# Cross-attention scores made with keys in rows, kept in an on-chip ring, with running maxima on VectorE and sums on GpSimd

### What does this kernel compute?

```python
def xattn(x, memory, mask, ...):            # x (2,128,512), memory (2,2048,512)
    q = split_heads(x @ wq.T + bq) / np.sqrt(HEAD_DIM)
    k = split_heads(memory @ wk.T + bk)
    v = split_heads(memory @ wv.T + bv)
    logit = jnp.einsum('bhqd,bhkd->bhqk', q, k)
    logit = jnp.where(mask[:, None, None, :], -jnp.inf, logit)
    out = jnp.einsum('bhqk,bhkd->bhqd', jax.nn.softmax(logit, axis=-1), v)
    return merge_heads(out) @ wo.T + bo

x = x + xattn(layernorm(x), ctx, mask, ...)
x = x + causal_self_attention(layernorm(x), ...)   # 128 tokens, 16 heads
x = x + moe_ffn(layernorm(x), ...)                 # 8 experts, top 2, and a shared one
```

### Which lines change?

Scores are made once, with 128 keys in rows and the 128 queries of four heads in columns (one `T` group is four such steps, 128x2048 in the four banks of `S`). ScalarE copies a group into a ring of 24 steps (`pt`). VectorE keeps a running maximum over the 16 key tiles of a block of four heads (`mx`), which is turned (`X`), reduced, and spread back to all rows (`M`); VectorE subtracts it from the ring in place, ScalarE takes the exponential in place, GpSimd adds up the sums in `acc`, and TensorE multiplies with V straight from the ring. The split context of a whole batch stays in memory and serves both head halves. K chunks of the next stage fill the second half of a stage. In the last stage the first batch's output projection, normalisation and self-attention projections are put between the steps, and TensorE makes the last block's sums.

```diff
+STEPS = OC * KT
+GROUP = BANK // T
+GROUPS = STEPS // GROUP
+PR = 24
...
+        LAST = [("oproj", 0), ("ln_sums", 0), ("T", 6), ("P", 1), ("B", 3), ("T", 7), ("P", 2), ("ln_root", 0), ("ln_rows", 0),
+                ("xT", 0), ("P", 3), ("sq", 0), ("X", 1), ("sk", 0), ("M", 1), ("B", 4), ("sv", 0), ("B", 5), ("P", 4), ("B", 6),
+                ("P", 5), ("B", 7), ("P", 6), ("P", 7), ("den", 0), ("sums", 3)]
...
         def order(s):
+            out = []
             if s == 0:
+                out += [("K", (0, 0)), ("C", 3), ("x", 0), ("K", (0, 1)), ("C", 4), ("q", 0), ("K", (0, 2)), ("C", 5), ("q", 1),
+                        ("K", (0, 3)), ("C", 6), ("mask", 0), ("K", (0, 4)), ("C", 7), ("K", (0, 5)), ("K", (0, 6)), ("K", (0, 7))]
+            before = {0: [("Pb", 6)], 1: [("Pb", 7)], 2: [("sums", s - 1)]} if s > 0 else {}
+            behind = {4: [("X", 0)], 5: [("M", 0), ("B", 0)], 6: [("B", 1)], 7: [("P", 0), ("B", 2)]}
+            for n in range(NCH):
+                out += [("T", n)] * (n < 6) + [("V", n)] + before.get(n, []) + behind.get(n, [])
...
+            if s + 1 == STAGES:
+                return out + LAST
+            behind = {0: [("T", 6), ("P", 1), ("B", 3)], 1: [("T", 7), ("P", 2)], 2: [("P", 3)], 3: [("X", 1)], 4: [("M", 1), ("B", 4)],
+                      5: [("B", 5)], 6: [("P", 4), ("B", 6)], 7: [("P", 5), ("B", 7)]}
+            for n in range(NCH):
+                out += [("K", (s + 1, n))] + behind[n]
+            return out
...
 # sync: the loads behind the last values
+            sp.wait_ge(bank_mm, turn["V", (STAGES - 1, NCH - 1)] + 1)
             sp.dma_start(x1[:, :, :], x.rearrange("b t d -> t b d")).then_inc(x1_in, 16)
...
 # gpsimd
+            def sum_step(s, t):
+                o, kt = t // KT, t % KT
+                if kt == 0:
...
+                    i = nc.gpsimd.tensor_copy(acc[:, o, :], pt[:, place(s, t), :])
+                else:
+                    pool.wait_ge(step_sum, sums_before(s, t))
+                    i = nc.gpsimd.tensor_tensor(acc[:, o, :], acc[:, o, :], pt[:, place(s, t), :], ALU.add)
+                i.then_inc(step_sum, 1)
...
 # tensor
+            def group_scores(s, g):
...
+                if s + g > 0:
+                    pe.wait_ge(group_out, s * GROUPS + g)
+                wait_turn(pe, "K", s, g % BLOCK_GROUPS * 2 + 1)
+                for t in range(g * GROUP, (g + 1) * GROUP):
...
+                    for h in range(HPC):
+                        rows = slice(h * HD, (h + 1) * HD)
+                        mm = nc.tensor.matmul(S[:, h, at:at + T], kT[rows, o, kt * P:(kt + 1) * P],
+                                              q_all[rows, oc, cols], start=True, stop=True)
+                mm.then_inc(group_mm, 1)
+            def turn_maxima(s, o):
+                pe.wait_ge(step_max, s * STEPS + (o + 1) * KT)
...
+                    mm = nc.tensor.transpose(turn_bank("X", s, o)[:, h * T:(h + 1) * T], mx[:, o, h * T:(h + 1) * T], ident[:, :])
...
 # scalar
+            def scores_out(s, g):
+                act.wait_ge(group_mm, s * GROUPS + g + 1)
+                last = s * STEPS + (g + 1) * GROUP - PR
+                if last > 0:
+                    act.wait_ge(step_pv, last)
+                    act.wait_ge(step_sum, last)
...
+                nc.scalar.copy(group_place(s, g).rearrange("p k (h t) -> p k h t", h=HPC),
+                               S[:, :, :].rearrange("p h (k t) -> p k h t", k=GROUP)).then_inc(group_out, 1)
+            def group_exps(s, g):
+                act.wait_ge(step_sub, s * STEPS + (g + 1) * GROUP)
+                at = group_place(s, g).rearrange("p k f -> p (k f)")
+                nc.scalar.activation(at, at, ACT.Exp).then_inc(group_exp, 1)
...
 # vector
+            def maximum(s, t):
+                o, kt = t // KT, t % KT
+                at, mask_col = pt[:, place(s, t), :], mask_cols[:, s // 2, kt:kt + 1]
...
+                    dve.wait_ge(step_max, s * STEPS + t)
+                    i = nc.vector.scalar_tensor_tensor(mx[:, o, :], at, mask_col, mx[:, o, :], ALU.add, ALU.max)
...
+            def subtract(s, t):
...
+                at = pt[:, place(s, t), :]
+                nc.vector.scalar_tensor_tensor(at, at, mask_cols[:, s // 2, kt:kt + 1], nm_rep[:, :], ALU.add, ALU.add).then_inc(step_sub, 1)
```

More of the change, by code:

```diff
@@ L143, in perceiver_kernel @@
[L143 to L158, removed]
@@ L178, in perceiver_kernel @@
         e_hi1 = sb("e_hi1", [P, 3, IC, D], F32R, late)
+        g_hi = sb("g_hi", [P, 2, FC, TOK], F32R, late)
+        g_lo = sb("g_lo", [P, 2, FC, TOK], F32R, late)
+        x1 = sb("x1", [P, B, D], F32, late)
+        rb_x = sb("rb_x", [P, D], F32, late)
+        rb_a = sb("rb_a", [P, D], F32, late)
         rb_v = sb("rb_v", [P, D], F32, late)
@@ L254, in perceiver_kernel @@
-        o_normed, o_summed, fold_made, fold_mm, a_done = (
-            sem(n) for n in ("o_normed", "o_summed", "fold_made", "fold_mm", "a_done"))
+        q_mm, q_made = sem("q_mm"), sem("q_made")
+        wraw_in = [[sem(f"wraw_in_{k}{h}") for h in range(2)] for k in "kv"]
+        w_made = [[sem(f"w_made_{k}{h}") for h in range(2)] for k in "kv"]
+        w_hi_act, w_hi_pool = sem("w_hi_act"), sem("w_hi_pool")
+        craw_in = [sem(f"craw_in_{n}") for n in range(CR)]
+        c_hi_made = sem("c_hi_made")
@@ L287, in order @@
             if s == 0:
[L289 to L295, removed]
[3 rows of a table removed]
[L299 to L328, removed]
@@ new lines, in order, with turn_bank, wait_turn, sum_on_tensor @@
+            for n in range(NCH):
+                out += [("K", (s + 1, n))] + behind[n]
+            return out
+        turns = [(what, n if what == "K" else (s, n)) for s in range(STAGES) for what, n in order(s) if what in ("K", "V", "X", "M")]
+        turn = {key: i for i, key in enumerate(turns)}
+        def turn_bank(what, s, n):
+            return TP[:, turn[what, (s, n)] % TB, :]
+        def wait_turn(eng, what, s, n):
+            eng.wait_ge(bank_out, turn[what, (s, n)] + 1)
+        def sum_on_tensor(s, t):
+            return s == STAGES - 1 and t >= KT
@@ L410, in store_queries @@
-            def store_queries():
-                sp.wait_ge(q_lo_out, 2)
-                for n, part in enumerate((q_hi, q_lo)):
-                    sp.dma_start(q_dram[n], part).then_inc(q_stored, 16)
-            def stage(s):
-                if s > 0:
-                    sp.wait_ge(s_mm, UNITS * s)
-                    load_queries(sp, s)
-                    if s % 2 == 0:
-                        load_mask(sp, s // 2)
-                for what, n in order(s):
-                    if what == "K" and n % 2:
-                        stack_keys(s, n)
-                        if s == 0 and n == 1:
-                            store_queries()
@@ L427, in _ @@
-            first()
-            for s in range(STAGES):
-                stage(s)
-            sp.wait_ge(v_mm, STAGES * NCH)
-            sp.dma_start(wo_x[:, :, :], xwT[3]).then_inc(late_w[0], 16)
+                sp.dma_start(mask_tiles, mask_dram.rearrange("b (k p) -> (b k) p", p=P)).then_inc(mask_tiles_in, 16)
+            first()
+            for n in range(4, NCH + CR):
+                load_chunk(n)
+                if n == 6:
+                    for kind in range(2):
+                        sp.dma_start(wraw[:, kind, 1], xwT[1 + kind][:, :, HW:2 * HW]).then_inc(wraw_in[kind][1], 16)
@@ L434, in _ @@
+            for n in range(NCH + CR, B * NCH):
+                load_chunk(n)
+            sp.wait_ge(bank_mm, turn["V", (STAGES - 1, NCH - 1)] + 1)
             sp.dma_start(x1[:, :, :], x.rearrange("b t d -> t b d")).then_inc(x1_in, 16)
@@ L545, in _ @@
-            constants()
-            folding()
+                    if what == "C" and (n % 2 or n >= NCH):
+                        pool.wait_ge(c_hi_made, n)
+                        rest_c(n)
+                    elif what == "W":
+                        split_w(n)
+                    elif what == "B" and not sum_on_tensor(s, n * GROUP):
+                        pool.wait_ge(group_exp, s * GROUPS + n + 1)
+                        for t in range(n * GROUP, (n + 1) * GROUP):
+                            sum_step(s, t)
@@ L547, in _ @@
+            nc.gpsimd.memset(ident[:, :], 0.0).then_inc(consts, 1)
+            nc.gpsimd.memset(epsc[:, :], EPS).then_inc(consts, 1)
+            pool.wait_ge(consts, 2)
+            nc.gpsimd.affine_select(out=ident[:, :], in_=ident[:, :], compare_op=ALU.not_equal, fill=1.0,
+                                    base=0, pattern=[[-1, P]], channel_multiplier=1).then_inc(consts, 1)
+            nc.gpsimd.memset(ones[:, :], 1.0).then_inc(consts, 1)
             mask_row()
-            for c in range(1, CS):
-                pool.wait_ge(c_hi_made, act_splits(0, c))
-                rest_c(0, c)
+            pool.wait_ge(c_hi_made, 1)
@@ L618, in project_q, with wait_bank @@
                 mm.then_inc(q_mm, 1)
+            def wait_bank(what, s, n):
```

(260 more changed lines are left out.)

603 lines of the change are left out of this document (190 added, 413 removed), and 3 rows, old and new, of the table out.

### What does the profiler show before the change?

The page is one execution under the profiler, slowest core; times in us unless marked ns, Lnnn a source line. Parts: engine busy times, 40 slices in busy tenths (PEclk is TensorE's granted clock), DMA queues, the critical chain, the costliest instruction groups (busy, mean ns, idle before and its releaser), DMA issues.

```text
span 563.8 us, 11691 instructions
## 1 busy us (share of the span) xinstructions
PE 543.1 (96%) x4772; PEld 488.8 (87%) x4772; DVE 355.0 (63%) x529; ACT 264.4 (47%) x463; POOL 85.8 (15%) x91
## 2 busy tenths in 40 slices
PE   7999899999999999999999999999799999999997
PEld 6999878999978999879999876784698999999996
DVE  6545777456685547584657575467566776676643
ACT  3215567123586134683224683565545555446521
POOL 4400561000742001822000002122000000000000
PEclk8999999999999999999999999999899999999999
DMA  8689923297822497722386893040426455546200
GB/s 299 192 229 236 241 73 103 77 223 194 219 77 72 111 246 183 172 79 66 81 219 141 230 410 141 2 151 1 141 88 220 150 178 196 209 163 223 74 1 37
DMA packets 34633, 86.64 MB, mean 154 GB/s; under 512 B 5373, under 2 KB 12541, under 8 KB 30344
## 3 DMA queue, kind: packets, MB, share of 16 engines
q1 hardware_dynamic: 25322, 66.18, 39.9%
q10 hardware_dynamic: 9264, 19.79, 11.5%
HBM read 59.20 MB, written 1.59 MB: 108 GB/s over the span
## 4 chain that ended last, share of the span: by engine, by line
PE 83%; DVE 6%; DMA 3%; issue 3%; ACT 3%; SPq 1%; ACTq 1%; DVEq 0%
PE TP L577 31%; PE O L577 11%; PE TP L709 10%; PE S L577 9%; PE O L724 6%; PE S L683 5%; PE TP L583 3%; PE S L583 2%; DVE nmx L1224 2%; SPq L407 1%; PE S L848 1%; PE O L583 1%; DMA wraw<-xwT 1%; ACT c_hi L978 1%; DMA craw<-ctxT 1%
## 5 line engine op out<-in xcount | busy, mean ns | idle before, releaser
L1022 ACT ACTIVATE prob<-S,nmx 128x1024 f32<-128x1024 f32 x64 | 71.7, 1120 | 39.0 <-DVE nmx L1224 37.5
L1224 DVE TENSOR_REDUCE nmx<-S 128x1 f32<-128x1024 f32 x64 | 77.9, 1217 | 13.3 <-PE S L683 13.3
L577 PE MATMUL TP<-c_hi,w_hi 128*128 128x256 f32 x256 | 75.4, 295 | 4.8 <-DVE c_lo L1179 2.4
L577 PE MATMUL TP<-c_hi,w_lo 128*128 128x256 f32 x256 | 73.2, 286 | 0.0
L577 PE MATMUL TP<-c_lo,w_hi 128*128 128x256 f32 x256 | 73.1, 286 | 0.0
L709 PE MATMUL TP<-ident,prob 128*128 128x128 f32 x512 | 66.7, 276 | 0.0
L709 PEld LDWEIGHTS TP<-ident,prob 128*128 128x128 f32 x512 | 57.1, 140 | 9.0 <-issue 4.8
L1334 DVE TENSOR_TENSOR e_lo<-eraw,e_hi 128x2048 fp32r<-128x2048 f32 x27 | 61.7, 2285 | 3.8 <-ACT e_hi L1074 3.7
L577 PE MATMUL TP<-x_hi,e_hi 128*128 128x256 f32 x216 | 61.8, 286 | 1.4 <-DVE x_lo L1376 1.4
L1268 DVE COPY pt<-TP 128x512 f32<-128x512 f32 x64 | 43.8, 685 | 30.6 <-PE TP L709 30.1
L577 PE MATMUL TP<-x_lo,e_hi 128*128 128x256 f32 x216 | 61.5, 285 | 0.0
(11 more groups left out here) (178 smaller groups left out, 1187.8 us busy)
## 6 DMA issues: line engine op xcount, KB each, us to landing
eraw<-w SPq DMA_DIRECT2D x27, 1024.0 KB, 4.8
kst<-pt SPq DMA_DIRECT2D x192, 128.0 KB, 3.6
craw<-ctxT ACTq DMA_DIRECT2D x29, 512.0 KB, 4.4
wraw<-xwT ACTq DMA_DIRECT2D x8, 512.0 KB, 5.3
craw<-ctxT SPq DMA_DIRECT2D x3, 512.0 KB, 8.8
qst<-q_parts SPq DMA_DIRECT2D x18, 64.0 KB, 2.7
prob<-xwT SPq DMA_DIRECT2D x1, 1024.0 KB, 9.6
q_parts<-prob SPq DMA_DIRECT2D x2, 512.0 KB, 4.2
```

Source lines behind the costliest of these rows:

```text
L577: mm = nc.tensor.matmul(out_ap, l, r, start=(ic == 0 and n == 0), stop=(ic == IC - 1 and n == 2))
L1022: nc.scalar.activation(home(h), S[:, 2 * (u % 2):2 * (u % 2) + 2, :].rearrange("p n k -> p (n k)"), ACT.Exp, bias=nmx[one], accum_out=den[ ...
L1224: nc.vector.tensor_reduce(nmx[:, h // HPC, half, h % HPC:h % HPC + 1], S[:, 2 * (u % 2):2 * (u % 2) + 2, :].rearrange("p n k -> p (n k)"), ...
```

### What were the times without the change?

| | before |
|---|---|
| median of three runs | 564.5 us |
| profiled execution, its own time | 565.6 us |
| its span in the profile | 563.8 us |
| PE busy | 543.1 us, 96% |
| weight load busy | 488.8 us, 87% |
| DVE (VectorE) busy | 355.0 us, 63% |
| ACT (ScalarE) busy | 264.4 us, 47% |
| POOL (GpSimd) busy | 85.8 us, 15% |
| mean granted TensorE clock | 0.99 |

### What was expected?

TensorE was taken to bound the stages: first key pass to 48 us, three stages at 63 us to 237, the last about 73 to 310, then 5, 36 and the experts' 162: about 512 us, range 491 to 537.

### Faster or slower?

The kernel now needs 14.2% more time.

The changed kernel takes 645.7 us (median of four runs, 642.39 to 647.06), where the kernel before took 564.75 us beside it: a ratio of 1.142, 95% interval 1.139 to 1.146, so 81 us slower. The forecast was 512.

What follows compares the result with a forecast made beforehand.

Steps and rivals of the forecast that it cites:

- All fit under TensorE: Cross-attention stage: VectorE about 54 us, ScalarE 31 plus some 15, GpSimd 38, all under TensorE's 58, with little slack.
- 0.75 us for a pass: VectorE in a stage: 64 passes over 128x512 at about 0.75 us, 48 us, about 54 with waits and outputs.
- 1.2 us for an add: GpSimd's sums in a stage: priced from 2386 ns for 128x1024, 38 us a stage.
- strongest way to slower: GpSimd's sums at 2.4 us beside busy VectorE need 76 us a stage, hold the ring; near 590 us; slower 0.05.
- TensorE's work in a stage: Cross-attention stage: TensorE needs about 58 us without the transposes; 63 us a stage taken for little slack.
- 32 score products: Scores in a stage: 32 matmuls took 1.10 us, so 128 take 4.4 us, the values product about as much.
- the middle stages: Three stages after the first key pass: 63 us each where 81.0 before, bringing the kernel to 237 us.
- The last stage: Last cross-attention stage: about 73 us, to 310; second half lacks projections to hide VectorE and waits for late loads.
- The first key pass: Before the stages: the first key pass ends near 48 us.
- The work behind the stage: After the last stage: self scores start some 5 us later, 36 us to the experts, whose 162 us stay.

### Why was the prediction wrong?

**The main cause.** The change puts additions over 128x512 on GpSimd beside VectorE passes that read two tiles from SBUF, and such pairs hold each other up. With the adds in, VectorE's running-maximum pass had a mean of 1183 ns and the adds 1488 ns; the kernel took 645.7 us. In that same kernel the passes that met no GpSimd work took at most 755 ns, and those beside the sums alone 1643 ns (median). With the sums left out, the pass had a median of 752 ns and the kernel took 572.6 us. Adds of other data that nobody waited for brought back 62 of these 73 us (634.5 us, mean pass 1188 ns); fills of about the same length in their place, with every wait for them kept, brought back only 14 (587.0 us, mean pass 780 ns). So the loss is the reading of SBUF by both engines, and not GpSimd's being late. With the maximum's scores taken from PSUM, all 120 passes took 739 to 754 ns, the 61 beside the sums included. Within the 73 us there is also a lower clock: in the second and third stage TensorE was granted 0.89 and 0.88 with the sums, and 0.98 and 1.00 without them. TensorE stands idle longer there (97 and 95 us a stage, 70 and 73 of them busy); what the clock adds by itself was not separated.

The Trainium skill states this on the page "SBUF — State Buffer", section "Who interferes with whom": a VectorE instruction with two SBUF inputs contends with a GpSimd instruction that reads SBUF, and not with one that only writes it. The runs agree on both halves, with a mean pass of 1183 ns beside adds and 780 beside fills. The same page of the Trainium skill, section "SBUF: two separate sides", says that whichever of the two starts first holds the shared ports for its whole instruction and that the other is blocked for as long. Here the trace differs in part: four passes and four adds took 7.1 us together, 1.8 us a pair, where the shortest of each, one after the other, would need 741 + 1259 = 2000 ns, so part of an add does go on beside a pass.

**"All fit under TensorE."** The forecast gave each engine its row as if it ran alone: 0.75 us for a pass, 1.2 us for an add. Alone both prices are about right (median 752 ns, shortest add 1259 ns). The step that failed is the overlap: both engines were taken to run side by side at these prices, and beside each other a pass took 1643 ns (median) and an add 1488 (mean). The rows before could not price it: VectorE's two-input split of the context took 1224 to 1226 ns in all 19 instances, and not one of the 19 ran beside a GpSimd instruction (kernel before, shortest, median, longest ns, first and last start us):

```profile
L1185 DVE TENSOR_TENSOR c_lo<-craw,c_hi x19: 1224/1226/1226, 36.5 to 300.4; 128x1024 fp32r<-128x1024 f32 x19
```

The forecast did come near this case with its strongest way to slower, adds of 2.4 us beside a busy VectorE that hold the ring, for 590 us, and gave slower 0.05. Its own terms do not reach that: 76 us in place of 63 in four stages adds at most 52 us to 512 and gives 564, no slower than before. The adds became only 1.5 us long; the larger damage was to VectorE's passes, which feed the exponentials and so everything behind.

**TensorE's work in a stage was set too low.** The forecast took 58 us, and 63 for a stage. It read 32 records in 1.10 us as 32 score products. They are 16: in the traces a 32-bit product of this kind leaves two records (the values product has 1024 records for 512 calls in the program), while a transpose leaves one. So a stage's 128 score products take 8.8 us and the values product 8.1, and not 4.4 each. With the sums left out a stage takes 70.7 us, and in the third, from 187 to 258 us, TensorE is busy 68 of 71. Against 81.0 before, the real gain of the middle stages is 10 us each, not 18: over three stages 22 us of the forecast's miss.

**The last stage was set too short.** The forecast allowed 73 us. With the sums left out it took 102 (from 258.5 to 360.0). The chain of that run, and its waits in this stretch (us in total, times, longest):

```profile
298.19 7.32 DMA wo_x<-xwT
305.55 5.89 PE TP L474 x8
...
PE S L482 <- DVE xn L1041: 11.1, 1, 11.1
...
PE TP L474 <- DMA wo_x<-xwT: 7.2, 1, 7.2
```

The eight like records in the chain of the kernel before:

```profile
345.14 3.44 PE S L583 x8
```

TensorE stands for 7.2 us until the output weights land, and for 11.1 us until the first batch's rows are normalised, while score groups, maxima and subtractions alternate with nothing from TensorE to cover them. Products that took 3.44 us before take 5.89 here, behind that wait: the granted clock is 0.80 on average from 291 to 360 us, so TensorE spends part of that stretch at the lower of its two levels (1.2 and 2.4 GHz), after standing for these waits. So the last stage adds 29 us to the forecast; how they divide between the waits, the clock and the uncovered passes was not tried. The first key pass came as forecast (47.5 us for 48). The work behind the stage was 8 us longer than forecast, most of it between the first batch's self scores and the experts: 43 us, where the forecast had 36 and the kernel before shows 34.

**The account.** 73 us for the sums, 22 for the stages, 29 for the last one and 8 behind it make 132; the miss was 645.7 - 512 = 134. Even with the sums left out the kernel took 572.6 us, 1.1% more than the kernel before: the second and third stage take 70.7 us each in place of 81.0, but the last takes 102, and the first, with the key pass ahead of it, ends near 117 us where it ended at 101. What the last stage would gain by earlier weights was not tried; the weights' place in memory is still in use by the context until the last values are made.

### What carries over to other kernels?

Before moving elementwise work to GpSimd, look at what VectorE does in the same stretch: busy shares that fit (65% and 37% here) say nothing if both read SBUF and VectorE has two inputs there. Price such a pair near its sum (1.8 us here, of 2.0) and not by its maximum, or give VectorE one input in PSUM (739 to 754 ns beside adds), or give GpSimd work that only writes (two-input passes of at most 753 ns beside fills). And before a row's count is turned into a price per product, divide the records by the calls in the program.

### What did the runs show of the hardware that was not expected?

- Who gives way depends on the gaps. The maxima wait for one another by a semaphore, and an add slips in between: mean 1183 ns for a maximum. The subtractions are issued without such a wait, keep 0.67 us each in a run of sixteen, and it is GpSimd that stands: a copy that takes 1.1 us at its shortest took 6.4 us beside them. That the gap is what decides is read from the traces and was not tried by itself.
- GpSimd's fills of 128x1024 kept 952 ns (median) beside the two-input passes, and the passes kept 752 ns.
- A one-input VectorE pass within SBUF is not safe either: the first maximum of a block (128x512, 486 ns median) took 1121 to 1132 ns in the three of eight that ran beside adds, and 481 to 489 in all eight with the sums left out. Fills hold it up too: with them in place of the adds, three took 1282 to 1293 ns. With its scores taken from PSUM it took 750 to 752 ns, beside adds or not.
